# Transformer layer on one core: the order of the queue's transposes and loads, the halves of the attention rows, and the last tile

## The chip, the cores and the metric

One core of a Trainium2 chip runs the whole layer in one launch. The metric is the device time of that core in microseconds (us), the median of several executions. One execution was profiled; its trace gives the start and length of each instruction.

## The reference, cut to what matters

The input x is (64, 64, 64, 2); a table of poles turns it into h, 64 sequences of 64 rows of 1024 (the "tok" stage). Then come two residual branches, each behind a layer norm without weights:

```python
h = _L0_tok_ref(L0_tok_A_abslog, L0_tok_A_phase, x, 1024)
h = h + _L0_attn_ref(_layernorm(h, axis=-1), L0_attn_Wqkv, L0_attn_Wo)
h = h + _L0_ffn_ref(_layernorm(h, axis=-1), L0_ffn_A_w, L0_ffn_B_w, L0_ffn_Wq_w, L0_ffn_keys)
```

Attention has 32 query heads of 32 and one key and one value head (qkv is 1024 by 1088), a linear bias on the position and a causal mask within a sequence of 64. The second branch scores 64 experts (rank 8) for each row, keeps the top 16 with a softmax over them, computes z = x A (1024 to 512), multiplies each group of 8 columns by its expert's gate, and multiplies by B (512 to 1024).

## The kernel before, in words

**Stages.** Until about 200 us the kernel computes h, writes it to an internal DRAM tensor h_rows and prepares the weights. After that it walks over 32 tiles of 128 rows (two sequences each). Every float32 operand of a large product is split into a float16 high part and a float16 low part (rows times hi and lo, three products), so that each product of 128 by K by N is three passes.

**The pipeline of steps.** `steps` runs a step i for i = -1 to 33. Four parts work on different tiles in one step: "next" on tile i+1 and i+2 (first norm; rows of x1), "attn" on tile i (q, k, v, scores, probabilities), "proj" on tile i-1 (attention times v, called `attend`, then the product with Wo, called o), "ffn" on tile i-2 (router r, product z with A, product f with B, result). `has` says which parts a step has: step 31 is the last with "attn", step 32 (`TILES`) has "proj" and "ffn" alone, step 33 "ffn" alone. Steps 4 to 29 are a hardware loop over pairs; the others are written out.

**Who does what.** Each engine has its own program, written out by hand in a fixed order, and waits on semaphores; an engine never overtakes itself. In one step TensorE (PE) does, in this order: kv and q_0 of tile i, the small transpose kT, q_1, then r and the first quarter of z, the scores, `attend` for both halves p, the rest of z, o_0 and o_1, f_0 and f_1. All large products go through the helper lines L511 (weights wr_s for r, wa_s for z, wo_s for o, wb_s for f, wqkv_s for kv) and L524 (q). VectorE (DVE) and ScalarE (ACT) split results into high (ACT: L694, L704, L747, L768, L776) and low parts (DVE: L1042, L1071, L1164, L1167, L1182), ACT takes the 32 exponentials of a tile (`exps(0)` and `exps(1)`, 16 heads each, L760), DVE takes the row maxima (L1139), divides (`scale`, L1173 and L1175), and adds the residual (`middle`, L1190 and L1193; `result`, L1200). GpSimd (POOL) computes 1/sqrt(variance) (`rstd`, L847 to L858).

**The queue.** All transfers are issued by SyncE (SP), one behind the other, each after its waits. The transposes to a layout with K on the partitions are DMA transposes within SBUF. In this text they have the names of what they fill:

- x1T (L390): the rows of the first norm; PE's kv and q of the next step read it.
- x2T (L383): the rows of the second norm; PE's r and z read it.
- zT (L399): the gated rows z; PE's f reads it.
- pT0, pT1 (L413): the two halves of the probabilities; PE's `attend` of the next step reads them.
- h_in and h_res (both L364) are loads of h for the first norm and for the residual, out (L420) is the store of a tile.

In a step SP has the order x2T, x1T, h_in, zT, h_res, pT0, pT1, out. zT waits for its low half z_lo (L1167); x1T for x1_lo (L1164), which DVE writes ahead of z_lo; h_res waits for both halves of o to be read by `middle`; pT0 and pT1 each wait for their low half (`low_probs`, L1182).

ACT copies the high half of the probabilities, p_rows (L776), for both p behind all 32 exponentials:

```python
if on("attn"):
    exps(1)
    ...
    for p in range(2):
        wait(act, probs_ready, 2 * i + p + 1)
        wait(act, probs_turned[p], 16 * i)
        act.activation(p_rows[:, p, 0, :], probs[:, p * HP:(p + 1) * HP], cp).then_inc(probs_hi, 1)
```

DVE's order around it is scale(0), middle(0), low_probs(0), scale(1), middle(1), statistics of the second norm (L1216), low_probs(1), the norm itself (L1056), result(0), result(1), and at the top of the next step x2_lo (L1071).

## Time and profile before

| what | us |
|---|---|
| median of 3 runs | 1509.45 |
| lowest and highest | 1508.36, 1509.58 |
| the profiled execution | 1510.9 |
| its span, first to last instruction | 1509.1 |
| PE busy in it | 1286.4 (85%) |
| DVE busy | 1054.9 (70%) |
| ACT busy | 719.1 (48%) |
| DMA queue of SP, share of 16 engines | 50.0% |

The span is what the trace covers; the time of the execution has 1.8 us more around it. Averages hide the stages: of 40 equal slices of the span PE is busy by 90% or more in slices 12 to 38 and little in the first six, so the tiles' stage and the first stage have to be read apart, by windows of the trace.

### The profile page before, as it was taken

To read this page: it belongs to the slowest core of one execution; us is meant where nothing else is said; L and a number is where in the kernel's file an instruction comes from. 1 tells how busy PE (TensorE), PEld (TensorE's weight loads), DVE (VectorE), ACT (ScalarE), POOL (GpSimd) and SP (SyncE) were. 2 spreads that over 40 slices of the span, in tenths; PEclk is the share of its full clock that TensorE was granted. 3 is DMA by queue.
4 is the path that set the end of the run, shared out by engine and by line. 5 is a ranking of instruction groups with operands and counts; after the bars stand their busy time and mean duration, and the time that the engine had idled before them with its cause. 6 is when DMAs were issued, how large, how long until landed. Compare 5 with 4: busy or idle time off the path is not lost.

```text
span 1509.1 us, 39860 instructions
## 1 busy us (share of the span) xinstructions
PE 1286.4 (85%) x15482; PEld 870.5 (58%) x15482; DVE 1054.9 (70%) x1734; ACT 719.1 (48%) x2794; POOL 219.4 (15%) x442
## 2 busy tenths in 40 slices
PE   2367723689999999999999999999999999999975
PEld 2245623566666666666666666666666666666632
DVE  6779946667777777777777777777777777777642
ACT  3142326455555555555555555555555555555520
POOL 2366600011111111111111111111111111111000
PEclk9978866799999999999999999999999999999988
DMA  5148833145555555555555555555555555555431
GB/s 193 41 110 211 209 98 101 27 85 106 106 107 106 106 106 106 106 106 106 106 106 106 106 106 106 106 106 106 106 106 106 106 106 106 106 106 108 94 80 49
DMA packets 339131, 161.25 MB, mean 107 GB/s; under 512 B 303504, under 2 KB 322064, under 8 KB 338976
## 3 DMA queue, kind: packets, MB, share of 16 engines
q1 hardware_dynamic: 338976, 158.84, 50.0%
q8 instruction: 140, 2.29, 0.6%
q14 instruction: 15, 0.12, 0.0%
HBM read 49.75 MB, written 33.55 MB: 55 GB/s over the span
## 4 chain that ended last, share of the span: by engine, by line
DVE 23%; PE 20%; ACT 18%; DMA 12%; SPq 12%; issue 10%; POOL 4%; DVEq 0%; POOLq 0%; ACTq 0%
ACT arena L760 14%; DMA arena<-arena 12%; PE ps L524 10%; PE ps L511 8%; SPq L413 8%; DVE arena L1130 4%; DVE arena L1139 2%; DVE arena L982 2%; DVE stage L1182 2%; POOL arena L827 2%; POOL arena L825 2%; DVE arena L1175 2%; SPq L390 1%; ACT stage L776 1%; SPq L364 1%
## 5 line engine op out<-in xcount | busy, mean ns | idle before, releaser
L524 PE MATMUL ps<-arena,wqkv_s 128*128 128x128 f16 x6144 | 360.2, 221 | 0.0
L760 ACT ACTIVATE arena<-arena 128x64 f32<-128x64 f32 x1024 | 339.8, 333 | 39.7 <-DVE arena L1139 39.7
L524 PEld LDWEIGHTS ps<-arena,wqkv_s 128*128 128x128 f16 x6144 | 354.3, 99 | 0.6
L511 PE MATMUL ps<-wo_s,arena 128*128 128x512 f16 x1536 | 336.7, 379 | 1.9 <-DVE arena L1042 1.9
L511 PEld LDWEIGHTS ps<-wo_s,arena 128*128 128x128 f16 x1536 | 150.2, 98 | 183.1 <-issue 2.1
L511 PE MATMUL ps<-wb_s,arena 128*128 128x512 f16 x768 | 173.0, 382 | 29.2 <-DMA arena<-arena 29.2
L847 POOL TENSOR_SCALAR arena<-arena 128x1 f32<-128x1 f32 x64 | 37.5, 587 | 1075.8 <-DVE arena L1216 897.7
L760 ACT ACTIVATION_READ_ACCUMULATOR arena<-arena 128x1 f32 x1024 | 191.4, 187 | 0.0
L511 PE MATMUL ps<-wa_s,arena 128*128 128x512 f16 x768 | 178.6, 383 | 0.0
L694 ACT ACTIVATE arena<-ps 128x512 f16<-128x512 f32 x128 | 76.4, 597 | 212.4 <-PE ps L524 185.2
L1042 DVE TENSOR_TENSOR arena<-ps,arena 128x512 f16<-128x512 f32 x128 | 85.2, 686 | 115.4 <-ACT arena L694 115.3
L464 PE MATMUL ps<-arena 128*128 128x256 f32 x256 | 76.9, 466 | 82.8 <-POOL arena L827 79.0
L511 PEld LDWEIGHTS ps<-wb_s,arena 128*128 128x128 f16 x768 | 73.2, 98 | 128.6 <-issue 36.8
L1182 DVE TENSOR_TENSOR stage<-arena,stage 128x1024 f16<-128x1024 f32 x64 | 76.8, 1199 | 91.4 <-ACT stage L776 91.4
L511 PEld LDWEIGHTS ps<-wa_s,arena 128*128 128x128 f16 x768 | 71.0, 99 | 83.2 <-issue 8.3
L464 PEld LDWEIGHTS ps<-arena 128*128 128x128 f32 x256 | 59.6, 239 | 96.1 <-issue 85.1
L704 ACT ACTIVATE arena<-arena 128x1024 f16<-128x1024 f32 x32 | 33.8, 1057 | 157.4 <-DVE arena L1056 157.4
L776 ACT ACTIVATE stage<-arena 128x1024 f16<-128x1024 f32 x64 | 67.1, 1048 | 86.8 <-DVE arena L1175 86.8
L1056 DVE TENSOR_SCALAR arena<-arena 128x1024 f32<-128x1024 f32 x64 | 51.9, 810 | 77.1 <-POOL arena L858 77.1
L1130 DVE SCALAR_TENSOR_TENSOR arena<-ps,consts,arena 128x512 f32<-128x512 f32 x128 | 89.4, 740 | 0.4 <-PE ps L542 0.4
L659 ACT ACTIVATE arena<-ps 128x512 f32<-128x512 f32 x64 | 37.9, 597 | 101.3 <-PE ps L464 101.3
L1175 DVE TENSOR_TENSOR arena<-arena 128x1024 f32<-128x1024 f32 x64 | 78.4, 1225 | 2.2
(152 smaller groups left out, 1454.7 us busy)
## 6 DMA issues: line engine op xcount, KB each, us to landing
arena<-h_rows SPq DMA_DIRECT2D x64, 512.0 KB, 4.4
h_rows<-arena SPq DMA_DIRECT2D x64, 256.0 KB, 4.2
out_rows<-arena SPq DMA_DIRECT2D x32, 512.0 KB, 3.5
stage<-in_L_attn_Wqkv SPq DMA_DIRECT2D x1, 4352.0 KB, 13.5
stage<-in_L_attn_Wo SPq DMA_DIRECT2D x8, 512.0 KB, 5.8
arena<-in_x SPq DMA_DIRECT2D x16, 128.0 KB, 4.4
wb_s<-in_L_ffn_A_w SPq DMA_DIRECT2D x1, 2048.0 KB, 18.5
stage<-in_L_ffn_B_w SPq DMA_DIRECT2D x1, 2048.0 KB, 8.2
```

Of the source, the lines that this page charges most:

```text
L413: sp.dma_start_transpose(pT[:, p].rearrange("w s u t -> w (s u) t"), p_rows[:, p].rearrange("t s w -> t (s w)")).then_inc(probs_turned[p], 16)
L464: mm = pe.matmul(ps[:, 4 + h, q * RW_:(q + 1) * RW_], d_full[b][:, h * DW_ + q * P:h * DW_ + (q + 1) * P], r_full[b][:, h * RW_:(h + 1) * ...
L511: mm = pe.matmul(dst, xt[:, s, k, :], w[:, ws, k, cols], start=(k == 0 and n == 0), stop=(k == ktiles - 1 and n == 2))
L524: mm = pe.matmul(bank[BANK_OF[user]][:, (m % 4) * P:(m % 4 + 1) * P], wqkv_s[:, ws, k, m * P:(m + 1) * P], x1T[:, s, k, :], start=(k == 0 ...
L694: act.activation(dst, bank[BANK_OF[user]], cp).then_inc(done, 1)
L760: ins = act.activation(v, v, ACT.Exp, bias=nmax[:, h:h + 1], accum_out=ssum[:, h:h + 1])
L776: act.activation(p_rows[:, p, 0, :], probs[:, p * HP:(p + 1) * HP], cp).then_inc(probs_hi, 1)
L1042: dve.tensor_tensor(t[:, 1, k0:k0 + nk, :].rearrange("p k t -> p (k t)"), bank[BANK_OF[user]], t[:, 0, k0:k0 + nk, :].rearrange("p k t -> ...
L1056: dve.tensor_scalar(dst, src, mv[:, l, 0:1], rs[:, l, 5:6], ALU.subtract, ALU.mult).then_inc(done, 1)
L1130: dve.scalar_tensor_tensor(probs[:, cols], bank[f"sc{n}"], c_score, alibi[:, cols], ALU.mult, ALU.add).then_inc(free[f"sc{n}"], 1)
L1175: dve.tensor_tensor(p3[:, hh, :], p3[:, hh, :], srec[:, hh].unsqueeze(2).broadcast_to([P, 16, SEQ]), ALU.mult).then_inc(probs_ready, 1)
L1182: dve.tensor_tensor(p_rows[:, n, 1, :], probs[:, n * HP:(n + 1) * HP], p_rows[:, n, 0, :], ALU.subtract).then_inc(probs_lo, 1)
```

## The change

It has four parts.

1. SP: zT is issued ahead of x1T and of the load h_in, directly behind x2T.
2. SP: pT0 is issued ahead of the load h_res (with its waits on both halves of o); pT1 stays behind it.
3. ACT: the copy of the first half of the probabilities (`high_probs(0)`) stands inside `exps(1)`, ahead of its ninth head (h = 24); the second half's copy stays behind.
4. In step 32 alone: PE does both `attend` and both halves of o of tile 31 ahead of r, z and f of tile 30, where it did o between z and f. ACT's and DVE's parts of that work move ahead likewise. z of tile 30 is then one run of 24 products.

The functions middle, low_attention and project of DVE, project of PE and high_probs of ACT are the old lines under a name.

```diff
@@ SP
+                if on("ffn"):
+                    wait(sp, z_lo, i - 1)
...
+                        filled(sp, "f_1", i - 1)
...
+                    sp.dma_start_transpose(zT.rearrange("p s k t -> p (s k) t"), z_rows).then_inc(z_turned, 16)
                 if on("next"):
                     wait(sp, x1_lo, i + 2)
...
-                if on("ffn"):
-                    wait(sp, z_lo, i - 1)
...
                 if on("attn"):
-                    if on("proj"):
-                        emptied(sp, "o_0", i)
...
-                    load(h_res, i, hres_loaded)
                     for p in range(2):
+                        if p == 1:
+                            if on("proj"):
+                                emptied(sp, "o_0", i)
...
+                            load(h_res, i, hres_loaded)
                         wait(sp, probs_lo, 2 * i + p + 1)
@@ PE
+                last = isinstance(i, int) and i == TILES
+                if last:
+                    attend(i, 0, odd)
+                    attend(i, 1, odd)
+                    project()
                 if on("ffn"):
                     wait(pe, x2_turned, 16 * (i - 1))
...
-                if on("proj"):
+                if on("proj") and not last:
                     attend(i, 0, odd)
                     attend(i, 1, odd)
@@ ACT
+                last = isinstance(i, int) and i == TILES
+                if last:
+                    for p in range(2):
+                        hi(f"a_{p}", i, halves(attT, 4 * p, 4), a_hi)
...
                     for h in range(n * 16, (n + 1) * 16):
+                        if h == 24:
+                            high_probs(0)
                         v = probs[:, h * SEQ:(h + 1) * SEQ]
...
-                    for p in range(2):
-                        wait(act, probs_ready, 2 * i + p + 1)
-                        wait(act, probs_turned[p], 16 * i)
-                        act.activation(p_rows[:, p, 0, :], probs[:, p * HP:(p + 1) * HP], cp).then_inc(probs_hi, 1)
+                    high_probs(1)
@@ DVE
+                last = isinstance(i, int) and i == TILES
+                if last:
+                    low_attention()
+                    project(0)
+                    project(1)
                 if on("ffn"):
...
-                if on("proj"):
-                    wait(dve, hres_loaded, 16 * i)
-                    wait(dve, out_stored, 16 * (i - 2))
-                    middle(0)
+                if on("proj") and not last:
+                    project(0)
                 if on("attn"):
                     low_probs(0)
                     scale(1)
-                if on("proj"):
-                    middle(1)
...
+                if on("proj") and not last:
+                    project(1)
```

SP in the step just ahead of the loop, before (128x16x128 is a transpose of 512 KB, 128x8x128 one of 256 KB; L390 is x1T, L399 zT, L364 h_in and then h_res, L413 pT0 and pT1):

```order
L383 DMA_TRANSPOSE arena<-arena 128x16x128
L390 DMA_TRANSPOSE arena<-arena 128x16x128
L364 DMA arena<-h_rows 128x1024
L399 DMA_TRANSPOSE arena<-arena 128x8x128
L364 DMA arena<-h_rows 128x1024
L413 DMA_TRANSPOSE stage<-stage 128x16x128 x2
L420 DMA out_rows<-arena 128x1024
```

and in the changed kernel (lines have moved: L390 is now zT, L397 x1T, L414 pT0 and pT1, L421 out):

```order
L383 DMA_TRANSPOSE arena<-arena 128x16x128
L390 DMA_TRANSPOSE arena<-arena 128x8x128
L397 DMA_TRANSPOSE arena<-arena 128x16x128
L364 DMA arena<-h_rows 128x1024
L414 DMA_TRANSPOSE stage<-stage 128x16x128
L364 DMA arena<-h_rows 128x1024
L414 DMA_TRANSPOSE stage<-stage 128x16x128
L421 DMA out_rows<-arena 128x1024
```

The small transpose has gone from fourth to second place, and the first of the two pT from sixth to fifth, ahead of h_res.

ACT in step 31, the last with "attn", in the changed kernel (L764 is the router's exponential, L704 the high part of `attend`'s result, L784 the exponentials, L792 the copy of z, L775 the copies of the probabilities; before, the second row of exponentials was one of x16 and both copies stood behind it):

```order
L764 ACTIVATE arena<-arena 128x64
L704 ACTIVATE arena<-ps 128x512 x2
L784 ACTIVATE arena<-arena 128x64 x16
L792 ACTIVATE arena<-arena 128x512
L784 ACTIVATE arena<-arena 128x64 x8
L775 ACTIVATE stage<-arena 128x1024
L784 ACTIVATE arena<-arena 128x64 x8
L775 ACTIVATE stage<-arena 128x1024
```

One copy has moved ahead of the last eight exponentials.

PE in steps 32 and 33, before (behind f of step 31):

```order
L511 MATMUL ps<-wr_s,arena 128x64 x24
L511 MATMUL ps<-wa_s,arena 128x512 x6
L559 MATMUL ps<-stage,arena 64x4x64 x24
L511 MATMUL ps<-wa_s,arena 128x512 x18
L511 MATMUL ps<-wo_s,arena 128x512 x48
L511 MATMUL ps<-wb_s,arena 128x512 x24
L511 MATMUL ps<-wr_s,arena 128x64 x24
L511 MATMUL ps<-wa_s,arena 128x512 x24
L511 MATMUL ps<-wb_s,arena 128x512 x24
```

and in the changed kernel (L560 is `attend`, L512 the products):

```order
L560 MATMUL ps<-stage,arena 64x4x64 x24
L512 MATMUL ps<-wo_s,arena 128x512 x48
L512 MATMUL ps<-wr_s,arena 128x64 x24
L512 MATMUL ps<-wa_s,arena 128x512 x24
L512 MATMUL ps<-wb_s,arena 128x512 x24
L512 MATMUL ps<-wr_s,arena 128x64 x24
L512 MATMUL ps<-wa_s,arena 128x512 x24
L512 MATMUL ps<-wb_s,arena 128x512 x24
```

The products with Wo, which stood between z and f of tile 30, have gone ahead of its r; between that z and that f nothing is left.

## Rows read from the trace of the kernel before

**Rows 1.** Windows: us, busy time (count) of each engine, granted clock, DMA share, GB/s.

```profile
600.00:900.00 300.00, 289.46 (x3652) 191.61 (x3651) 214.80 (x391) 158.72 (x665) 30.87 (x96) 1.00 0.54 107
```

**Rows 2.** Groups by line, PE, 340 to 1420 us: busy, mean ns, idle before.

```profile
L511 PE MATMUL ps<-wb_s,arena 128*128 128x512 f16 x696 | 155.2, 379 | 23.8 <-DMA arena<-arena 23.8
...
L511 PE MATMUL ps<-wr_s,arena 128*128 128x64 f16 x696 | 25.2, 193 | 14.5 <-DMA arena<-arena 14.2
```

**Rows 3.** Timeline of one step of the loop: start, us, engine, what, [idle before].

```profile
892.56 0.87 PE L511 MATMUL ps<-wr_s,arena 128*128 128x64 f16 x24 [0.60 <-DMA arena<-arena]
...
904.92 1.90 SPq L390 DMA_TRANSPOSE arena<-arena  x1
905.08 0.69 DVE L1167 TENSOR_TENSOR arena<-arena 128x512 f16<-128x512 f32 x1 [0.44 <-ACT arena L768]
...
908.07 1.23 SPq L399 DMA_TRANSPOSE arena<-arena  x1
...
912.79 5.35 PE L511 MATMUL ps<-wb_s,arena 128*128 128x512 f16 x24 [0.82 <-DMA arena<-arena]
```

**Rows 4.** Timeline of the last steps, zT and the f behind it.

```profile
1494.92 1.24 SPq L399 DMA_TRANSPOSE arena<-arena  x1
...
1498.00 7.18 PE L511 MATMUL ps<-wb_s,arena 128*128 128x512 f16 x24 [5.48 <-DMA arena<-arena]
```

**Rows 5.** Timeline of the same step of the loop, probabilities and second norm.

```profile
910.26 1.04 ACT L776 ACTIVATE stage<-arena 128x1024 f16<-128x1024 f32 x1
911.33 1.23 DVE L1182 TENSOR_TENSOR stage<-arena,stage 128x1024 f16<-128x1024 f32 x1 [2.74 <-ACT stage L776]
...
914.91 0.34 SPq L364 DMA_DIRECT2D arena<-h_rows  x1
...
915.59 7.04 SPq L413 DMA_TRANSPOSE stage<-stage  x2
915.64 1.17 DVE L1182 TENSOR_TENSOR stage<-arena,stage 128x1024 f16<-128x1024 f32 x1
...
920.83 1.21 DVE L1071 TENSOR_TENSOR arena<-arena 128x1024 f16<-128x1024 f32 x1
...
924.18 3.24 SPq L383 DMA_TRANSPOSE arena<-arena  x1
```

**Rows 6.** Chain that ended last, one step earlier: start, us, what.

```profile
878.00 3.97 SPq L413
882.35 2.89 SPq L413
...
886.39 6.05 DMA arena<-arena
```

**Rows 7.** Timeline, the next step's r, and one exponential of it in the middle of exps(1).

```profile
929.52 0.86 PE L511 MATMUL ps<-wr_s,arena 128*128 128x64 f16 x24
...
943.46 1.22 DVE L1175 TENSOR_TENSOR arena<-arena 128x1024 f32<-128x1024 f32 x1
...
945.09 0.33 ACT L760 ACTIVATE arena<-arena 128x64 f32<-128x64 f32 x1
```

**Rows 8.** Timeline, PE's waits in steps 1 and 2.

```profile
271.96 1.11 PE L493 MATMUL ps<-ident,stage 128*128 128x128 f32 x4 [10.35 <-DVE scales L937]
...
319.35 0.45 PE L584 MATMUL ps<-ident,arena 128*128 128x128 f32 x1 [4.19 <-ACT arena L714]
319.59 7.70 PE L524 MATMUL ps<-arena,wqkv_s 128*128 128x128 f16 x96
```

**Rows 9.** Timeline, steps 31 to 33.

```profile
1441.18 5.36 SPq L413 DMA_TRANSPOSE stage<-stage  x2
...
1453.05 1.46 PE L511 MATMUL ps<-wr_s,arena 128*128 128x64 f16 x24 [10.00 <-DMA arena<-arena]
...
1480.61 1.96 SPq L383 DMA_TRANSPOSE arena<-arena  x1
1485.03 1.46 PE L511 MATMUL ps<-wr_s,arena 128*128 128x64 f16 x24 [6.84 <-DMA arena<-arena]
```

More of the change, by code:

```diff
@@ L750, in step, with high_probs @@
                     act.activation(r_exp, r_exp, ACT.Exp).then_inc(route_exp, 1)
-                if on("proj"):
+                if on("proj") and not last:
                     for p in range(2):
                         hi(f"a_{p}", i, halves(attT, 4 * p, 4), a_hi)
+                def high_probs(p):
+                    if isinstance(i, int) and i == 0:
+                        act.wait_ge(wo_lo, WO_PARTS)
+                    wait(act, probs_ready, 2 * i + p + 1)
+                    wait(act, probs_turned[p], 16 * i)
+                    act.activation(p_rows[:, p, 0, :], probs[:, p * HP:(p + 1) * HP], cp).then_inc(probs_hi, 1)
                 def exps(n):
@@ L1098, in step, with middle, low_attention, project @@
                     split_wo(3)
+                def middle(n):
+                    user = f"o_{n}"
+                    filled(dve, user, i)
+                    cols = slice(n * HALF, (n + 1) * HALF)
+                    dve.scalar_tensor_tensor(h_mid[1 - odd][:, cols], bank[BANK_OF[user]], c_proj, h_res[:, cols],
+                                             ALU.mult, ALU.add).then_inc(free[BANK_OF[user]], 1)
+                    emptied(dve, user, i)
+                    dve.bn_stats(bn[:, 1, 6 * n:6 * n + 6], h_mid[1 - odd][:, cols]).then_inc(stats2, 1)
+                def low_attention():
+                    for p in range(2):
+                        lo(f"a_{p}", i, attT, 4 * p, 4, a_hi, 2 * (i - 1) + p + 1)
+                def project(n):
+                    if n == 0:
+                        wait(dve, hres_loaded, 16 * i)
+                        wait(dve, out_stored, 16 * (i - 2))
+                    middle(n)
+                    if n == 1:
+                        wait(dve, stats2, 2 * i)
+                        apart(dve)
+                        dve.bn_aggr(mv[:, 1, :], bn[:, 1, :]).then_inc(mv_ready[1], 1)
+                last = isinstance(i, int) and i == TILES
[3 more added lines that the diff above has]
+                    project(1)
                 if on("ffn"):
@@ L1146, in step @@
                     row_max(0)
-                if on("proj"):
-                    for p in range(2):
-                        lo(f"a_{p}", i, attT, 4 * p, 4, a_hi, 2 * (i - 1) + p + 1)
+                if on("proj") and not last:
+                    low_attention()
                 if on("attn"):
@@ L1183, in low_probs @@
                                       ALU.subtract).then_inc(probs_lo, 1)
-                def middle(n):
-                    user = f"o_{n}"
-                    filled(dve, user, i)
-                    cols = slice(n * HALF, (n + 1) * HALF)
-                    dve.scalar_tensor_tensor(h_mid[1 - odd][:, cols], bank[BANK_OF[user]], c_proj, h_res[:, cols],
-                                             ALU.mult, ALU.add).then_inc(free[BANK_OF[user]], 1)
-                    emptied(dve, user, i)
-                    dve.bn_stats(bn[:, 1, 6 * n:6 * n + 6], h_mid[1 - odd][:, cols]).then_inc(stats2, 1)
                 def result(n):
@@ L1204, in step @@
                     scale(0)
-                if on("proj"):
-                    wait(dve, hres_loaded, 16 * i)
-                    wait(dve, out_stored, 16 * (i - 2))
-                    middle(0)
+                if on("proj") and not last:
+                    project(0)
                 if on("attn"):
@@ L1211, in step @@
                     scale(1)
-                if on("proj"):
-                    middle(1)
-                    wait(dve, stats2, 2 * i)
-                    apart(dve)
-                    dve.bn_aggr(mv[:, 1, :], bn[:, 1, :]).then_inc(mv_ready[1], 1)
+                if on("proj") and not last:
+                    project(1)
                 if on("attn"):
```

32 lines of the change are left out of this document (15 added, 17 removed).

## The prediction

> **What bounds the kernel now.** I read the windows first, since the averages of the page mix two stages. In 300 us of the tiles' stage PE is busy for 289.46, its granted clock is 1.00 (the upper level, 2.4 GHz), DVE is busy for two thirds and ACT for half [rows 1]. PE is the bound there, so only its idle time can be won. The groups by line say where it idles: from 340 to 1420 us, 29 steps, it waits 23.8 us ahead of f and 14.2 us ahead of r, both for a DMA transpose, and nowhere else for more than 1 us [rows 2]. That is 38.0 us, 1.3 a step, and the most that the loop can give.
>
> *The wait ahead of f.* f needs zT. The timeline shows the gated rows' low half done at 905.08 + 0.69 = 905.77, but SP issues zT only at 908.07, since x1T (904.92) and h_in stand ahead of it. PE is ready at 912.79 - 0.82 = 911.97 and starts at 912.79 [rows 3].
>
> *The wait ahead of r.* r needs x2T. Its rows are done at 920.83 + 1.21 = 922.04, but SP issues it at 924.18, because the two pT, which began at 915.59, held SP for 7.04 us, and out came behind them. pT0 began so late because h_res (914.91) stands ahead of it; its own data were ready at 911.33 + 1.23 = 912.56 [rows 5]. One step earlier the chain has the parts: pT0 3.97 us, pT1 2.89, and 6.05 from x2T's issue to PE's start [rows 6]. The next r happens not to wait (929.52) [rows 7]; others wait about 1 us.
>
> **Part 1, zT first.** zT can go at about 906.0. Alone in the queue it took 1498.00 - 1494.92 = 3.1 us to PE's start [rows 4]; behind x1T it took 4.7 [rows 3]. It lands at 909.1 to 910.7, and PE wants it at 912.0, or at 911.4 once r no longer waits. The wait of 23.8 us goes, with 0.7 us to spare at the worse bound. What is late instead is x1T, from 904.92 to about 907.3, and h_in, to 909.3. x1T is read by the next kv, at 912.79 + 5.2 - 1.4 = 916.6; with 6.05 us, the longest landing in the rows, it is there at 913.4. h_in is wanted by the first norm only behind x2's low half, after 920. Both cost nothing while that cover of 3 us and more holds.
>
> **Part 3, the copy among the exponentials.** It removes nothing: 1.04 us of ACT move from behind the exponentials into them, so they end at 911.2 instead of 910.16. But DVE had stood idle for 2.74 us for the copy and then did 1.23 us of subtraction before it could turn to the second half [rows 5]. Now the copy ends near 908.7, DVE subtracts at once, in time that was idle, and is free when the exponentials end. Its reciprocal starts at 911.4, where it started at 911.33 + 1.14 = 912.47. So all that follows, the second half's scaling, o's second half, the statistics, the norm and x2's low half, is 1.1 us earlier: 922.04 becomes 920.9. The copy waits for the first half's scaling; in the step with no wait ahead of r that ends at 943.46 + 1.22 = 944.68, and ACT reaches the head at 945.09 [rows 7]. 0.4 us to spare: no stall, but this is the tightest place of the change.
>
> **Part 2, pT0 ahead of h_res.** pT0's rows are ready at about 910.1, and SP is free of h_in by then. It takes 4 us; h_res follows once o is read, at about 914; pT1 waits for its own rows, 915.64 + 1.17 - 1.1 = 915.7, and holds SP until 918.8; out goes at 920, x2T at 921.1. That is 3 us earlier than 924.18, of which 1.1 is part 3's. With the loaded landing of 6.05 PE has it at 927.2, with the 4.4 of a lone x2T (1485.03 - 1480.61) [rows 9] at 925.5. PE wants it at 929.52 - 1.42 = 928.1 with both waits gone. So the 14.2 us go too, with 0.9 to 2.6 us to spare.
>
> The loop gives 38.0 us. PE's products are not touched.
>
> **Steps 0 and 1.** Two waits of the start hang on the same DVE chain: the preparation of the last weight, 10.35 us, behind DVE's second subtraction of step 0, and kT of step 2, 4.19 us, behind ACT's copy of the second norm [rows 8]. Each gets 1.1 us shorter: 2.2 us. If the wait is taken over by something else it is 0.
>
> **Part 4, the last tile.** Here I expect a loss. PE is done with f of step 31 at 1453.05 - 10.00 = 1443.05 [rows 9]. `attend` of half 1 needs pT1. In the loop it could go right behind its rows; here that is about 1441.8, and with a landing of 4.4 to 6.05, 5.2 in the middle, it is there at 1447.0. `attend` and the split of its result by ACT and DVE bring o's start to 1449.4. o is 48 products, twice the 24 that take 5.2 us at full clock: 10.4. PE has idled some 5 us; after 4.19 us of idle 96 products took 7.70 us, against 5.52 at full clock, 2.2 more [rows 8]. o ends at 1462.0. Then r, 0.86, and z, 24 products, 5.3: 1468.1. Now nothing covers zT, which o covered before: 5.48 us, as in the last step. f at the slow clock is 7.18 [rows 4]: 1480.8. x2's low half of tile 31 stands behind `result` on DVE: 0.8 + 1.2 + 0.2 to x2T's issue, 1482.9; 4.4 to r of tile 31, 1487.3, or 1487.0 as DVE's side has gained 0.3 us in that step. Before, it was 1485.03, less the 0.75 of step 31's own wait that I have counted: 1484.3. So part 4 costs 2.7 us. The bounds: pT1 at 4.4 us and both bursts at full clock, 5 us less, a gain of 2.3; a landing of 6.05 and the router's DVE work late by 1 us, a loss of 4.7. I take the middle, since in these rows PE runs slow after each idle of over 4 us.
>
> The Trainium skill (DMA: Bandwidth & Descriptors, the section on the anatomy of one DMA) fits a DMA at about 2.0 us plus its bytes at 436 GB/s, for another issuing path: as an estimate 3.2 us for pT1 and 2.6 for zT. By it part 4 would cost about 1 us less. The measured 4.4 and 3.1 say that it is short here.
>
> **The sum.** -38.0 - 2.2 + 2.7 = -37.5 us. The profiled execution took 1510.9, 1.45 above the median of 1509.45; it becomes 1473.4, the median 1472.0, 2.5% less. About 0.2%, 3 us, is what a measurement of this kernel can tell from no change.
>
> **Rivals.**
> - *r still waits* (0.12). The queue serves what is in it in order: pT0 now comes right behind x1T and h_in, SP is held longer than 3.97 us, pT1 slips back, and x2T lands as before. For it: 6.05 us loaded against 4.4 alone, and 0.9 us to spare. Against: the DMA share is 0.54 [rows 1]. Then 14.2 us stay: 1486. The Trainium skill (same page, the section on queues, rings and completion order) says that each DMA engine takes its descriptors in ring order, which is what this rival needs; the trace's two landings agree.
> - *The last tile gains* (0.10). If PE's clock stays up and pT1 lands fast, part 4 gives 2.3 us: 1467.
> - *ACT stalls inside the exponentials* (0.03), the slower one. Should the first half's scaling come late by w beyond the 0.4 us, eight exponentials and all of the chain to x2T are late by w. Up to 0.9 us that is hidden; from w = 2.3 the step is longer than before (0.9 + 1.42). At w = 3 it is 0.7 us in each of 29 steps, +20: 1530. Nothing in the rows makes DVE so late.
> - *Nothing moves* (0.03). SP's order isn't what holds it, and a wait of x1T by kv takes the place of both: it would have to land 9 us after its issue. About 1509.
> - *The forecast* has 0.72.
>
> **Numbers.** 1472; its own range is 1468 to 1478, from the bounds of part 4 (-5, +2), of the start (+2) and up to 2 us of waits that remain. The range for 8 in 10 takes in the gain at the end and most of the first rival: 1466 to 1484. Faster 0.94, same 0.03, slower 0.03.
>
> **What would show it.** In the changed profile: f's wait ahead gone from the groups but for the two last steps, where there are now two of about 5.5; r's gone but for steps 32 and 33; steps of 36.1 us (929.52 - 892.56 - 0.82) instead of 37.5 (with 1.3 of waits); DVE's idle of 2.74 ahead of the first subtraction gone; pT0 issued near its rows and no SP row of 7 us; the end from step 31's f to the last row some 3 us longer. It is wrong if PE waits in the loop for ACT or DVE ahead of o, if x1T shows up ahead of kv, or if the last steps got shorter.

## The result and the profile after

| | before | changed |
|---|---|---|
| median, us | 1508.9 (4 runs) | 1483.91 (4 runs) |
| lowest and highest | 1508.1, 1509.58 | 1480.22, 1489.73 |
| ratio, 95% interval | 1 | 0.9838 [0.9801, 0.9875] |
| profiled execution, its span | 1510.9, 1509.1 | 1480.22, 1478.4 |

The median before is 1508.9 here, with one run more than in the table ahead of the prediction. The change makes the kernel 1.6% faster, where 2.5% was forecast: a third of the expected gain is missing. The waits of TensorE (PE) show an idle that the forecast had not counted. From 340 to 1390 us of the changed kernel, the loop and the steps next to it, these are all of PE's waits:

```profile
core 0 of [0], span 1478.4 us
engine line waited for: us in total, times, longest us
PE ps L512 <- issue: 20.4, 12, 2.0
```

The waits for transposes are gone without rest, both groups of [rows 2]. In their place stands an idle of 20.4 us that the profile puts down to "issue", that is to nothing it shows. The groups by line say where (busy, mean ns, idle before):

```profile
L512 PE MATMUL ps<-wb_s,arena 128*128 128x512 f16 x693 | 154.3, 379 | 0.0
...
L512 PE MATMUL ps<-wqkv_s,arena 128*128 128x64 f16 x696 | 25.1, 193 | 20.4 <-issue 20.4
L512 PE MATMUL ps<-wr_s,arena 128*128 128x64 f16 x696 | 25.0, 193 | 0.0
```

It is ahead of kv, the first product of a step, and 12 times in 26 steps: at every second step. The hardware loop has two steps in its body and runs through it 13 times, so these are its 12 turns, where the program jumps back. The timeline of two neighbouring steps shows one without the turn and one with it:

```profile
627.34 1.23 SPq L390 DMA_TRANSPOSE arena<-arena  x1
...
632.24 3.33 SPq L414 DMA_TRANSPOSE stage<-stage  x1
632.61 5.34 PE L512 MATMUL ps<-wb_s,arena 128*128 128x512 f16 x24
...
637.79 0.86 PE L512 MATMUL ps<-wqkv_s,arena 128*128 128x64 f16 x24
...
642.49 3.32 SPq L383 DMA_TRANSPOSE arena<-arena  x1
...
664.83 1.70 SPq L397 DMA_TRANSPOSE arena<-arena  x1
...
666.74 1.05 SPq L364 DMA_DIRECT2D arena<-h_rows  x1
668.14 3.50 SPq L414 DMA_TRANSPOSE stage<-stage  x1
...
668.69 5.34 PE L512 MATMUL ps<-wb_s,arena 128*128 128x512 f16 x24
...
672.04 0.34 SPq L364 DMA_DIRECT2D arena<-h_rows  x1
673.14 2.89 SPq L414 DMA_TRANSPOSE stage<-stage  x1
675.68 0.87 PE L512 MATMUL ps<-wqkv_s,arena 128*128 128x64 f16 x24 [1.65 <-issue]
```

In both, f starts without a wait and kv should follow 5.18 us behind f's start. At 637.79 it does; at 675.68 it comes 1.8 us late (1.65 are listed, as an idle is counted from the modelled end of f). It is not x1T that kv waits for: x1T was issued at 664.83, 10.85 us ahead, where 8.86 us were enough one step earlier (628.93 to 637.79). What both steps share is the new order: pT0 is issued at 668.14, 0.5 us ahead of f, where before it was issued 2.8 us behind f's start [rows 3, 5], and x1T and h_in are issued just ahead of it.

The 13th pass is the control that the trace holds by itself. It has the same order and pT0 is issued 0.4 us ahead of f as ever, but behind it the program leaves the loop and does not jump back. There kv is on time:

```profile
1334.27 5.34 PE L512 MATMUL ps<-wb_s,arena 128*128 128x512 f16 x24
1339.45 0.86 PE L512 MATMUL ps<-wqkv_s,arena 128*128 128x64 f16 x24
```

So it takes both, the jump and the new order.

**What comes at the turn.** The DMA queues have one that is not the kernel's, called "instruction"; a packet of it brings 16 KB. The DMA view of half a microsecond shows it (GB/s in 40 equal slices; then the queues: packets, MB, share of 16 engines). Before, 915.0 to 915.5, with f at 912.79 and kv at 917.98:

```profile
GB/s 0 0 0 0 0 0 0 0 0 0 0 0 0 0 0 0 0 0 1311 0 0 0 0 0 0 0 0 0 0 0 0 0 0 0 0 0 0 0 0 0
...
q8 instruction: 1, 0.02, 13.0%
```

The engines hold nothing else here, and the slice of 1311 GB/s, the 19th, puts the packet at 915.23, 2.4 us behind f's start. In the changed kernel, 672.5 to 673.0, with f at 668.69 and kv at 675.68:

```profile
GB/s 287 266 307 307 287 266 307 266 328 287 266 307 307 266 287 266 307 328 287 246 328 266 307 266 246 207 106 1333 21 20 20 0 20 20 20 20 20 20 20 20
...
q1 hardware_dynamic: 406, 0.10, 88.2%
q8 instruction: 1, 0.02, 14.4%
```

Now the engines are full of pT0's small packets up to the slice of 1333 GB/s, the 28th, at 672.84, 4.15 us behind f's start. From the packet to kv are 2.8 us in both. The packet comes 1.7 us later, and so does kv. Its own share is no greater than before (14.4% against 13.0% of the window), so it isn't slower once it moves: it starts late. The trace does not show when it was asked for. This reading became the theory to be tested.

The Trainium skill (Runtime: NRT & Kernel Launch, "Instruction fetch mechanics") says that an engine's program is streamed in blocks of 16 KiB by the sequencer's own DMA queue, and that "Branching breaks sequential prefetch": a taken branch to a target outside the two blocks at hand costs a fetch before execution can go on. The trace agrees on the block, on the queue and on the place; it adds that with idle DMA engines the turn costs PE next to nothing: in the kernel before 0.8 us are listed, at three turns, and from f's start to kv's it is 1.9 us in all, at five.

**Where the 30.7 us of the two profiled executions lie.** Start to f of step 2: 347.40 before, 339.18 now, -8.2. From there to f of step 31: 1090.3 and 1067.0, -23.3. From there to the end: 71.4 and 72.2, +0.8. A step without any wait takes 35.95 us from f to f, 29 of them 1042.6. So the loop before had lost 47.7 us, and now loses 24.4: 12 turns of 1.87 us (37.82 from 447.07 to 484.89, less 35.95), and 1.6 us where an idle of 1.96 us at the turn was followed by a stretch at the lower level of the granted clock (0.50, that is 1.2 GHz, from 1120 to 1123 us, and 1.00 again from 1123), q taking 7.15 us in place of 5.52:

```profile
1111.33 5.34 PE L512 MATMUL ps<-wb_s,arena 128*128 128x512 f16 x24
1118.63 0.87 PE L512 MATMUL ps<-wqkv_s,arena 128*128 128x64 f16 x24 [1.96 <-issue]
1119.34 7.15 PE L525 MATMUL ps<-arena,wqkv_s 128*128 128x128 f16 x96
```

### The profile page after: what moved, and what is told of

Its sections match the earlier page's. It is cut to its first block, busy times and chain, and to the rows that moved or that the text cites. A ratio compares the mean times of both kernels' runs of the same rounds, so it can differ in the third digit from the quotient of the medians.

```text
span 1478.4 us, 39861 instructions
## 1 busy us (share of the span) xinstructions
PE 1279.7 (87%) x15482; PEld 872.1 (59%) x15482; DVE 1056.3 (71%) x1734; ACT 718.1 (49%) x2794; POOL 220.2 (15%) x442
## 4 chain that ended last, share of the span: by engine, by line
PE 76%; DVE 8%; issue 6%; POOL 4%; ACT 4%; DMA 2%; SPq 0%; DVEq 0%; POOLq 0%; ACTq 0%
PE ps L512 46%; PE ps L525 22%; PE ps L543 3%; PE ps L560 3%; ACT arena L784 2%; DVE arena L1001 2%; POOL arena L846 2%; POOL arena L844 1%; PE ps L465 1%; DMA arena<-arena 1%; DVE arena L1005 1%; DVE wo_s L1082 0%; DVE scales L1264 0%; DMA h_rows<-arena 0%; PE ps L494 0%
## 5 line engine op out<-in xcount | busy, mean ns | idle before, releaser
L784 ACT ACTIVATE arena<-arena 128x64 f32<-128x64 f32 x1024 | 339.9, 333 | 49.9 <-DVE arena L1189 49.9
L512 PE MATMUL ps<-wo_s,arena 128*128 128x512 f16 x1536 | 338.0, 380 | 3.3 <-DVE arena L1061 3.3
L512 PEld LDWEIGHTS ps<-wo_s,arena 128*128 128x128 f16 x1536 | 150.4, 98 | 185.6 <-issue 3.7
L784 ACT ACTIVATION_READ_ACCUMULATOR arena<-arena 128x1 f32 x1024 | 191.7, 187 | 0.0
L512 PE MATMUL ps<-wb_s,arena 128*128 128x512 f16 x768 | 174.6, 385 | 11.0 <-DMA arena<-arena 11.0
L704 ACT ACTIVATE arena<-ps 128x512 f16<-128x512 f32 x128 | 76.4, 597 | 218.1 <-PE ps L525 201.1
L512 PE MATMUL ps<-wa_s,arena 128*128 128x512 f16 x768 | 177.3, 381 | 0.0
L512 PEld LDWEIGHTS ps<-wb_s,arena 128*128 128x128 f16 x768 | 75.8, 99 | 104.8 <-DMA arena<-arena 12.0
L512 PEld LDWEIGHTS ps<-wa_s,arena 128*128 128x128 f16 x768 | 70.8, 98 | 82.7 <-issue 7.3
L714 ACT ACTIVATE arena<-arena 128x1024 f16<-128x1024 f32 x32 | 33.8, 1057 | 145.4 <-DVE arena L1075 145.4
L775 ACT ACTIVATE stage<-arena 128x1024 f16<-128x1024 f32 x64 | 67.1, 1049 | 50.6 <-DVE arena L1224 50.6
## 6 DMA issues: line engine op xcount, KB each, us to landing
wb_s<-in_L_ffn_A_w SPq DMA_DIRECT2D x1, 2048.0 KB, 18.7
```

Source lines behind the costliest of these rows:

```text
L512: mm = pe.matmul(dst, xt[:, s, k, :], w[:, ws, k, cols], start=(k == 0 and n == 0), stop=(k == ktiles - 1 and n == 2))
L704: act.activation(dst, bank[BANK_OF[user]], cp).then_inc(done, 1)
L784: ins = act.activation(v, v, ACT.Exp, bias=nmax[:, h:h + 1], accum_out=ssum[:, h:h + 1])
```

## The experiments

Two theories stood against each other for the 20.4 us.

- **Theory F**: the fetch of instructions at the turn waits in the DMA engines behind data packets that the change moved to just this moment, pT0's above all.
- **Theory L**: the turn costs PE some 1.7 us whatever the traffic, and before it was hidden, since PE stood waiting ahead of f while the rest of its instructions came in. Take away the wait, and it surfaces.

F expects the idle to go when pT0 goes elsewhere, and to come back with other traffic; L expects it in every kernel whose f does not wait, and in none whose f does. Ratios are to the kernel before on the same chip. "Waits for DMA" and "issue" are PE's idle put down to each between 340 and 1400 us, without the last steps behind f of step 31 where these reach into that stretch. All variants at a glance, the text of each behind it:

| kernel | median, us | ratio [95%] | waits for DMA | issue |
|---|---|---|---|---|
| part 1 alone | 1495.8 | 0.9914 [0.9894, 0.9933] | 26.3 | 0.6 |
| part 2 alone | 1518.39 | 1.0062 [1.0046, 1.0079] | 33.8 | 16.0 |
| part 3 alone | 1519.64 | 1.0068 [1.0051, 1.0085] | 32.5 | 18.7 |
| changed, without part 2 | 1479.06 | 0.9817 [0.9792, 0.9842] | 11.8 | 0 |
| changed, without part 4 | 1479.53 | 0.9801 [0.9784, 0.9818] | 0 | 19.2 |
| changed, again | 1481.77 | 0.9835 [0.9815, 0.9854] | 0 | 19.7 |
| changed, pT0 held in every step | 1483.01 | 0.9862 [0.9836, 0.9888] | 16.1 | 0.4 |
| changed, pT0 held at the turn only | 1463.04 | 0.9702 [0.9682, 0.9721] | 0.3 | 0.2 |
| changed, loop written out | 1460.44 | 0.9698 [0.9675, 0.9722] | 0 | 0 |
| before, loop written out | 1501.57 | 0.997 [0.9956, 0.9985] | 31.4 | 0 |
| before, loads behind zT | 1504.44 | 0.9984 [0.9969, 0.9998] | 31.8 | 1.4 |
| before, loads at f's start | 1523.1 | 1.0101 [1.0085, 1.0116] | 35.8 | 15.6 |
| written out, without part 2 | 1466.98 | 0.973 [0.9716, 0.9744] | 3.9 | 0 |
| written out, without part 3 | 1469.14 | 0.9738 [0.9725, 0.9751] | 1.8 | 0 |
| written out, without part 4 | 1457.27 | 0.9663 [0.9647, 0.968] | 0 | 0 |

### Part 2 undone

In the changed kernel h_res goes ahead of pT0 again:

```diff
                 if on("attn"):
+                    if on("proj"):
+                        emptied(sp, "o_0", i)
...
+                    load(h_res, i, hres_loaded)
                     for p in range(2):
-                        if p == 1:
...
-                            load(h_res, i, hres_loaded)
```

> The changed kernel with part 2 undone: h_res, with its waits on both halves of o, stands ahead of pT0 again. Theory F: PE's idle of 1.7 us at each turn of the hardware loop (ahead of kv, put down to issue) is the fetch of the loop's first instructions, which now meets pT0's packets in the DMA engines. Here pT0 goes out only about 2.9 us behind f's start, as before, when the fetch is on its way: the idle falls from 1.7 to under 0.6 us, 20.4 us in all to under 7, and r waits for x2T again by 0 to 0.5 us in a step. Median 1466 to 1476. Rival L: the idle is there because PE no longer waits ahead of f, so that nothing lets its instruction stream catch up; pT0 has no part in it. Then the idle stays at 1.7 us and r's wait comes on top: 1482 to 1492.

Measured 1479.06 us (1473.53 to 1482.37), 0.9817 [0.9792, 0.9842]. The idle at the turn is gone; r's waits are back in 14 of 29 steps:

```profile
L511 PE MATMUL ps<-wb_s,arena 128*128 128x512 f16 x696 | 155.0, 379 | 0.0
...
L511 PE MATMUL ps<-wr_s,arena 128*128 128x64 f16 x696 | 25.2, 193 | 11.9 <-DMA arena<-arena 11.8
L511 PE MATMUL ps<-wqkv_s,arena 128*128 128x64 f16 x696 | 25.1, 193 | 0.2
```

f has no wait in this kernel, and kv none either: L falls here. The time is above F's range of 1466 to 1476, since r waits more than F's text allowed. As a whole the kernel is no slower than the changed one. Part 2 took 11.8 us from r's waits and put 20 at the turn.

### pT0 held back, in every step and at the turn only

pT0 stays ahead of h_res, but its transpose waits until f_0 is filled. In the first kernel that holds for every step, in the second for the second step of the loop's body alone:

```diff
+                        if on("ffn") and p == 0:
+                            filled(sp, "f_0", i)
+                            apart(sp)
                         sp.dma_start_transpose(pT[:, p].rearrange("w s u t -> w (s u) t"),
```

```diff
+                        if not isinstance(i, int) and odd == 1 and p == 0:
+                            filled(sp, "f_0", i)
+                            apart(sp)
                         sp.dma_start_transpose(pT[:, p].rearrange("w s u t -> w (s u) t"),
```

> The changed kernel, in which pT0 also waits until PE has filled f_0 of the step, some 2.6 us behind f's start (it went out 0.5 us ahead of it). Theory F: the fetch has left by then, the idle at the loop's turn falls under 0.6 us; pT1, out and x2T go about 1 us later than now, still in time for r. Median 1460 to 1470. Rival L: the idle stays at 1.7 us, median as the changed kernel, 1480 to 1490.

> The changed kernel, in which pT0 waits for f_0 only in the second step of the loop's body, the one whose f stands ahead of the turn. Where pT0 waited in every step, r waited for x2T in the steps that are not at the turn only (14 waits, 16.1 us) and the idle at the turn was 0.2 us. Theory F: both are gone now, PE idles under 3 us in the loop, 20 us less than in the changed kernel: 1458 to 1466. Rival L: the idle at the turn is 1.7 us, as in the changed kernel, 1480 to 1490.

Every step: 1483.01 us, 0.9862 [0.9836, 0.9888]; the idle at the turn is 0.4 us in sum, but r waits 16.1 us, 14 times, 13 of them in steps that have no turn ahead of them (the one behind a turn is 0.49 us). The median is where L had expected it and not where F had; the idle decides between them, not the time. Holding pT0 costs next to nothing at the turn and some 1.2 us elsewhere. That gave the second kernel: 1463.04 us (1460.58 to 1465.47), 0.9702 [0.9682, 0.9721], 19 us faster than the changed kernel on the same chip, by an edit that only makes the queue wait. All that PE waits for from 340 to 1400 us:

```profile
PE ps L563 <- DMA stage<-stage: 2.8, 1, 2.8
PE ps L515 <- DVE arena L1064: 1.4, 1, 1.4
PE ps L515 <- DMA arena<-arena: 0.3, 1, 0.3
PE ps L515 <- issue: 0.2, 1, 0.2
```

The first two are steps 31 and 32. At a turn its timeline reads:

```profile
665.04 1.00 SPq L364 DMA_DIRECT2D arena<-h_rows  x1
666.77 5.34 PE L515 MATMUL ps<-wb_s,arena 128*128 128x512 f16 x24
669.62 1.93 SPq L417 DMA_TRANSPOSE stage<-stage  x1
671.96 0.86 PE L515 MATMUL ps<-wqkv_s,arena 128*128 128x64 f16 x24
```

pT0 is issued 2.85 us behind f's start, the instruction packet comes 2.4 us behind f's start, ahead of pT0, and kv is on time. x1T and h_in stand where the change put them, so these two alone do not make the fetch late. This is the cleanest of the runs for F: the same loop, the same instructions on PE, no wait ahead of f, and the idle follows pT0.

### The loop written out

The 26 steps of the loop are written out one by one, in the changed kernel and in the kernel before. No turn, nothing else changed:

```diff
-    for i in range(FIRST, STEADY[0]):
...
-    with eng.Fori(STEADY[0] // 2, STEADY[1] // 2) as j:
...
-    for i in range(STEADY[1], LAST + 1):
+    for i in range(FIRST, LAST + 1):
         body(i, i % 2, lambda part, i=i: has(part, i))
```

> The changed kernel with its 26 loop steps written out: there is no turn, the same instructions run straight on. Both theories: the 12 idles of 1.7 us go, and with them PE's fall to the lower clock level behind one of them; 1480 to 1490 becomes 1455 to 1466, and the runs spread less. If the fetch of any instruction, not only of a jump's target, suffered from the busy DMA engines, there would be new idles put down to issue in places all over a step: over 1470.

> The kernel before with its loop written out. In it PE idled 0.8 us in all at the turns. Theory F and rival L both: the turn cost next to nothing there, 1505 to 1509. If it were under 1500, the turn would have cost something in a way that the idle ahead of kv does not show, and the loss in the changed kernel would be less new than it looks.

Changed: 1460.44 us (1457.59 to 1462.03), 0.9698 [0.9675, 0.9722], and the trace knows no wait of PE at all between 340 and 1390 us; its steps are 35.95 or 35.96 us long, one like the other. No new idle appears elsewhere, though the instruction queue goes on bringing packets (at 668.81, 677.41, 683.09 and 690.06 us, for four): what is late is late only behind a jump. Before: 1501.57, 0.997 [0.9956, 0.9985], a little under the 1505 to 1509 expected. f waits 27.6 us, more than in the loop, and r 3.8, some 10 less. The loop is worth 0.3% to the kernel before and 1.4% to the changed one. Written out, the change gives 1460.44 against 1501.57, 41 us.

### Each part alone

In the kernel before, part 1 alone moves zT ahead of x1T and h_in, part 2 alone moves pT0 ahead of h_res, part 3 alone puts the copy at h = 24, each by its own lines of the change's diff. The three in short:

```diff
+                    sp.dma_start_transpose(zT.rearrange("p s k t -> p (s k) t"), z_rows).then_inc(z_turned, 16)
                 if on("next"):
                     wait(sp, x1_lo, i + 2)
```

```diff
                     for p in range(2):
+                        if p == 1:
...
+                            load(h_res, i, hres_loaded)
```

```diff
                     for h in range(n * 16, (n + 1) * 16):
+                        if h == 24:
+                            high_probs(0)
```

> The kernel before with part 1 alone: zT ahead of x1T and h_in. The prediction gave it the waits ahead of f, 23.8 us from 340 to 1420 us, and kept r's, 14.2. Expected: f does not wait in the loop; r waits as before or up to 0.8 us more in a step, since PE now gets to it earlier while x2T is still behind the two pT. If r's waits grow by what f's lose (they are in one ring: PE, o, second norm, x2T, r), part 1 alone gives nearly nothing: 1500 to 1506. If the waits are separate, 1481 to 1486. The turn of the loop stays cheap, under 0.5 us, as pT0 goes out late.

> The kernel before with part 2 alone: pT0 ahead of h_res. Its rows are ready at 912.56 in the step that the prediction read, f starts at 912.8, so pT0 goes out at f's start and not 2.8 us behind it. Theory F: the fetch at the loop's turn, which left for the DMA engines 2.3 us behind f's start, now meets pT0: idle of 1 to 1.7 us at the 12 turns. r's waits (14.2 us) go. Sum: -14 + 12 to 20: 1502 to 1508. Without theory F: 1488 to 1492.

> The kernel before with part 3 alone: the first half's copy among the exponentials. x2T's rows are 1.1 us earlier, but pT0 is held by h_res until o is read, itself 1.1 us earlier, so SP's row is 1.1 us earlier. r's waits fall from 14.2 us to under 3, f's stay: 1492 to 1500. The turn stays cheap.

Part 1 alone: 1495.8 us, 0.9914 [0.9894, 0.9933]. f's waits are 0, but r's rise from 14.2 [rows 2] to 26.3 us: PE reaches r earlier and x2T is no earlier. What is taken away ahead of f (23.8 us) comes back by half ahead of r, so the time lies between the two cases of the expectation.

Part 2 alone and part 3 alone make the kernel slower: 1518.39 us, 1.0062 [1.0046, 1.0079], and 1519.64, 1.0068 [1.0051, 1.0085]. Part 2's groups:

```profile
L512 PE MATMUL ps<-wb_s,arena 128*128 128x512 f16 x672 | 149.8, 379 | 33.8 <-DMA arena<-arena 33.8
L512 PE MATMUL ps<-wqkv_s,arena 128*128 128x64 f16 x672 | 24.3, 193 | 16.0 <-issue 16.0
L512 PE MATMUL ps<-wr_s,arena 128*128 128x64 f16 x672 | 24.2, 193 | 0.0
```

r's waits of 14.2 us go, f's grow by 10 [rows 2], which was not expected and takes the time above the 1502 to 1508, and 16.0 us stand at the turn. Here f waits for 33.8 us and the turn idles all the same: L falls a second time.

The expectation of part 3 alone missed: the turn did not stay cheap. pT0 still stands behind h_res, but is issued 1.8 us behind f's start (607.93 for 606.11) in place of 2.8, ahead of the fetch, and the turn costs 18.7 us. r's waits fall to 1.0 us as expected, and f's grow from 23.8 to 31.6. So pT0 ahead of the fetch is what counts. Over the 12 turns of each of the ten looped kernels without added loads the two cases part cleanly: where pT0 is issued less than 2.0 us behind f's start kv is 1.1 to 2.3 us late, where it is issued 2.5 us behind it or later kv is 0.5 us late at most, and nowhere is it issued in between.

### Without part 4, and the changed kernel once more

`last` is never true, in the programs of PE, ACT and DVE alike:

```diff
-                last = isinstance(i, int) and i == TILES
+                last = False
```

> The changed kernel without part 4: steps 32 and 33 in the old order. The profile of the changed kernel has 72.2 us from the start of f of step 31 to the end, the kernel before 71.4; the prediction said +2.7 for part 4. Expected 0.5 to 3 us faster than the changed kernel on the same chip; in the profile 71 to 72 us from that f to the end, less what part 3 gives the second norm. If part 4 gains, it is slower than the changed kernel.

> The changed kernel once more, on the chip of the runs beside it, to compare them with: 0.980 to 0.987 of the kernel before, 12 idles of 1.3 to 2 us at the turn.

Without part 4: 1479.53 us, 0.9801 [0.9784, 0.9818]; the changed kernel again 1481.77, 0.9835 [0.9815, 0.9854], with 19.7 us at the turn. The intervals of the two ratios overlap, the traces say more. From f of step 31 to the end the kernel takes 72.2 and 73.5 us with part 4 (two executions), 70.7 without it. Part 4 costs 1.5 to 2.8 us. The tail without part 4 waits twice ahead of r and once ahead of f:

```profile
1406.66 5.34 PE L512 MATMUL ps<-wb_s,arena 128*128 128x512 f16 x24
1420.87 1.46 PE L512 MATMUL ps<-wr_s,arena 128*128 128x64 f16 x24 [8.87 <-DMA arena<-arena]
...
1453.12 1.46 PE L512 MATMUL ps<-wr_s,arena 128*128 128x64 f16 x24 [6.88 <-DMA arena<-arena]
...
1466.19 7.24 PE L512 MATMUL ps<-wb_s,arena 128*128 128x512 f16 x24 [5.47 <-DMA arena<-arena]
```

### Other traffic at the turn

If F holds, transfers that have nothing to do with pT should do the same to the kernel before. Two plain loads of 512 KB, into rows that nothing reads, were put first right behind zT, then behind o_1's filling, which is when f starts:

```diff
+                if not isinstance(i, int):
+                    filled(sp, "o_1", i)
+                    apart(sp)
+                    sp.dma_start(stage[:, 0:HID], h_dram[bass.ds(i * P, P), :]).then_inc(extra, 16)
+                    sp.dma_start(stage[:, HID:2 * HID], h_dram[bass.ds(i * P, P), :]).then_inc(extra, 16)
```

(the first without the wait on o_1).

> The kernel before with two more loads of 512 KB a loop step, issued right behind zT into a part of stage that nothing reads then; they keep the DMA engines busy in the 2 to 3 us behind f's start, when they were idle before. The output is the reference's. Theory F: with other traffic than pT0 the idle at the turn appears as well, 0.8 to 2 us at each of 12 turns, 10 to 20 us in all. Rival L: under 1 us in all, as before. The waits of f and r may grow for the traffic itself, so the idle put down to issue decides, not the time.

> The kernel before, with two plain loads of 512 KB (into rows that nothing reads) issued once o has filled its first tile, which is when f starts, so that they are under way when the fetch of instructions at the loop's turn comes, 2.3 us behind f's start. Theory F (the fetch waits among whatever packets the DMA engines hold, transposes or not): TensorE idle ahead of kv put down to issue, 12 times, 0.8 to 2 us each, 10 to 24 us in sum where the kernel before has 0.8; the time rises by those and by what the loads take from f's and r's waits, to 1515 to 1535 us. Rival T (only the transposes of p do it, as they hold the engines in another way): that idle stays under 3 us in sum, and the time is within 1505 to 1515 us. In steps without the turn neither expects idle ahead of kv.

The first missed its aim: 1504.44 us, 0.9984 [0.9969, 0.9998], 1.4 us at the turn where F had expected 10 to 20. The loads were issued 3.2 us ahead of f (605.43 for 608.59) and the packet came 2.4 to 2.9 us behind it, when they were mostly over (115 GB/s in that half microsecond). It tells nothing either way. The second hit: 1523.1 us (1522.57 to 1526.9), 1.0101 [1.0085, 1.0116], and

```profile
PE ps L517 <- DMA arena<-arena: 35.8, 41, 1.4
PE ps L517 <- issue: 15.6, 12, 2.1
```

Waits for transposes are as before (35.8 against 38.0 us), and 15.6 us stand at the turn, 12 times. The packet lies 3.1 to 3.6 us behind f (f at 613.86), with the engines full:

```profile
617.00:617.50 0.50, 0.50 (x4) 0.20 (x2) 0.50 (x1) 0.00 (x0) 0.50 (x1) 1.00 1.10 410
```

Plain loads do it as transposes do.

One turn of each of seven kernels shows the chain in numbers. The packet comes 2.4 us behind f's start in the kernel before, with part 2 undone and with pT0 held at the turn, and kv is late by 0.1 us at most; it comes 3.5 us behind f with the added loads, 3.6 with part 3 alone, 4.1 with part 2 alone and 4.15 in the changed kernel, and kv is late by 1.0, 1.2, 1.5 and 1.8. In all seven kv follows the packet by 2.6 to 2.9 us. The view does not name the engine that a packet is for; this fixed distance ties it to PE.

### What parts 2 and 3 are worth without a turn

In the written-out changed kernel part 2 is undone as above, or part 3:

```diff
                     for h in range(n * 16, (n + 1) * 16):
-                        if h == 24:
-                            high_probs(0)
...
                     exps(1)
+                    high_probs(0)
                     high_probs(1)
```

> The changed kernel with the loop's 26 steps written out, and part 2 undone (h_res ahead of pT0). There is no turn, so what differs from the unrolled changed kernel (1460.4 us, no idle of TensorE in the loop) is part 2's own worth. Theory F with the reading that part 2 takes away r's wait: r waits for zT-type transfers 0.6 to 0.9 us in nearly every step, 16 to 24 us in sum, so 1476 to 1485 us. Rival (part 2 was worth nothing once part 1 stands, and r's wait in the rolled run came with the turn): r's waits under 4 us in sum, 1458 to 1465 us.

> The changed kernel with the loop's 26 steps written out, and part 3 undone (the copy of the high halves of part 0 stands behind all four exponentials of part 1 again). As the prediction has it, the copy's place sets when pT0 lands and so when h_in, x1T and zT follow: without part 3 pT0 starts some 2.5 us later, and r or f waits 0.3 to 0.8 us in each of 26 steps, 8 to 20 us in sum: 1468 to 1480 us. Rival (the queue has that slack once part 2 stands): no waits in the loop beyond 3 us in sum, 1458 to 1465 us.

Without part 2 1466.98 us (0.973 [0.9716, 0.9744] against 0.9698), without part 3 1469.14 (0.9738 [0.9725, 0.9751]). Both expectations were too high: r and f together wait 3.9 us where 16 to 24 were expected, and 1.8 where 8 to 20 were. Up to f of step 31 their steps take 5.7 and 2.8 us more in sum than the 35.96 of the kernel that has all parts. So with zT first, one of the two parts removes most of r's waits (26.3 us with part 1 alone, in the loop) and the second adds little. In the loop the kernel without part 2 had r waiting for 11.8 us, written out for 3.9: the loop adds to r's waits by itself. Most of the rest of part 3's worth lies where the prediction put it, in the start. Without it and with it (idle before, in both written-out kernels):

```profile
272.33 1.11 PE L489 MATMUL ps<-ident,stage 128*128 128x128 f32 x4 [10.39 <-DVE scales L950]
...
320.07 0.45 PE L580 MATMUL ps<-ident,arena 128*128 128x128 f32 x1 [4.21 <-ACT arena L719]
```

```profile
270.30 1.12 PE L489 MATMUL ps<-ident,stage 128*128 128x128 f32 x4 [9.53 <-DVE scales L951]
...
316.25 0.30 PE L580 MATMUL ps<-ident,arena 128*128 128x128 f32 x1 [3.08 <-ACT arena L719]
```

Behind the second wait the clock adds to it: q takes 7.86 us without part 3 and 5.52 with it (granted clock 0.68 and 1.00 from 320 to 328 us).

### The best version

Written out and without part 4, the two findings together.

> The changed kernel with the loop written out and without part 4. Written out it took 1460.4, 0.970 of the kernel before. Part 4 cost 1.5 us by the profiles (72.2 against 70.7 us from the f of step 31 to the end): 1457 to 1461, 0.966 to 0.970.

1457.27 us (1456.27 to 1459.2), 0.9663 [0.9647, 0.968], faster than both kernels of this case. The written-out kernel with part 4 has 0.9698, with an interval that just touches this one; from f of step 31 to the end it takes 74.9 us, and this one 72.1.

## Why the prediction was wrong, step by step

**The step that failed** is the one of part 2, "pT0 ahead of h_res". It was costed by who reads pT and who is queued behind it on SP, and its price at PE was put at nothing. It has one: in 12 of 29 steps it sits in the DMA engines when PE's instructions for the next turn must come through them. 12 x 1.87 = 22.4 us, and 1.6 us of lower clock in the profiled execution. Part 3 has a share in it, as it too brings pT0 ahead of the fetch. No row of the prediction was about the turn of the loop; "nowhere else for more than 1 us" [rows 2] was read as though the turn were free in itself, when it was free because the engines were idle just then. None of the rivals named it. This is shown by part 2 undone, by pT0 held at the turn, by the written-out loop, by the 13th pass, and from the other side by the loads added to the kernel before.

**The loop's waits, -38.0.** The mechanism was right: f's and r's waits went in every step, as forecast, and so x1T and h_in, which went later, cost nothing. The size was too small, and 38.0 was not the most that the loop could give. From f to f the loop before had lost 47.7 us; by the starts of the same trace 27.3 of them lie ahead of f, 18.1 ahead of r and 1.9 ahead of kv at the turns. An idle that is counted from a modelled end is short: o takes 10.52 us by its row, but f starts 10.36 behind it when it need not wait, so each listed wait lacks some 0.16 us, 7 us over 46 of them. Another 0.9 are four waits of r that are too short to be listed. This error was in the kernel's favour: without the turn the change gives 41 us, by which 1472 would have been too cautious.

**Steps of 36.1 us** were forecast; they are 35.95, and 37.8 with the turn.

**Part 3.** Right in its working, with DVE's idle ahead of the first subtraction gone (2.74 us in the step shown [rows 5]): the changed kernel's group has 2.5 us left in all.

```profile
L1231 DVE TENSOR_TENSOR stage<-arena,stage 128x1024 f16<-128x1024 f32 x57 | 68.3, 1198 | 2.5
```

ACT never stalled in the exponentials so that PE would have waited for it. But part 3 was one of the two that bring pT0 ahead of the fetch, and alone it is a loss of 10 us.

**Part 2's timing.** pT0 was expected at its rows, 1.9 us ahead of f, and was issued 0.4 to 0.6 ahead of it, as h_in held SP until then (666.74 + 1.05). x2T was expected 9.1 us behind PE's readiness for f, and is issued 9.9 behind f (642.49 for 632.61) where before it was 11.4 [rows 3, 5]. No row of SP holds 7 us any more. r does not wait.

**The start, -2.2.** The two waits of [rows 8] became 9.27 and 3.08 us, 1.1 less each, as worked out, and the pair of written-out kernels, with 0.9 and 1.1 less, shows that it is part 3's doing. The profiled execution gained 8.2 us up to f of step 2; the other 6 lie in the wait for the first transpose (24.82 to 21.27), which is 24.2 and 21.9 us in two written-out kernels that are alike there, and in stretches with more of the upper clock (q of step 2 takes 7.15 us for 7.70 [rows 8]).

**Part 4, +2.7.** A loss was forecast and came: 1.5 to 2.8 us. The steps, behind the end of step 31's f at 1411.5:

```profile
1410.75 1.77 SPq L414 DMA_TRANSPOSE stage<-stage  x1
...
1415.04 0.85 PE L560 MATMUL ps<-stage,arena 128*64 128x256 f16 x12 [2.74 <-DMA stage<-stage]
...
1417.31 11.83 PE L512 MATMUL ps<-wo_s,arena 128*128 128x512 f16 x48 [1.42 <-DVE arena L1061]
...
1440.54 6.98 PE L512 MATMUL ps<-wb_s,arena 128*128 128x512 f16 x24 [5.52 <-DMA arena<-arena]
...
1454.04 1.46 PE L512 MATMUL ps<-wr_s,arena 128*128 128x64 f16 x24 [6.52 <-DMA arena<-arena]
```

pT1's landing is 4.3 us, at the lower of the two bounds; o starts 5.8 us behind f's end (6.35 forecast) and takes 11.83 (12.6); zT uncovered is 5.52 (5.48), f 6.98 (7.18). By the fit of a DMA in the Trainium skill (DMA: Bandwidth & Descriptors, the section on the anatomy of one DMA) pT1 would have landed in 3.2 us: the measured 4.3 says again that this is short for a transpose of this size here.

**The rivals.** "r still waits" did not come: no wait ahead of r in the loop. "The last tile gains" and "ACT stalls" did not either. The ratio puts 1509.45 at 1485.0, outside the forecast's own range and just past the wide one, for a reason that was in none of the cases.

**Still open.** Why the packet comes 1.7 us late when pT0's own packets are short was not tried further; the trace shows the packet only once it moves. Nor was pT0 issued at any turn between 2.0 and 2.5 us behind f, where the limit lies. And why r waits more in the loop than written out (14.2 us and 3.8 before, 11.8 and 3.9 without part 2) was not looked into.

## What to carry to other kernels

In these kernels a hardware loop has a transfer of its own at its turn, and it shares the DMA engines with the data. When a change moves transfers towards the last product ahead of the turn, look for the packets of the instruction queue in the trace and keep the two or three microseconds ahead of them clear, by a wait on something that is due anyway; or write the loop out, if the program's size allows it. And when a wait is removed, sum it from start to start of the same product in steps with and without it, not from the idle that is listed.

## What the runs showed of the hardware that was not expected

- kv comes 0 to 0.5 us late at the 12 turns of the kernel before, where the fetch that is shown meets idle DMA engines. PE's listed idle there is 1.3 to 1.7 us on average with a 512 KB transpose or two plain 512 KB loads in flight.
- Two edits that each look like a gain for a queue (pT0 ahead of a load, an earlier copy) made the kernel 0.6 and 0.7% slower by themselves, and one that only makes a transfer wait (pT0 at the turn) made it 1.3% faster.
- Writing 26 steps out in place of a loop of two cost nothing that was seen: in the kernel before it gave 0.3%, with no new wait of PE put down to issue.
